# A new order of the steps of one iteration on four engines of a software-pipelined attention phase

### What is the reference?

```python
x = x + tanh(g_xattn[0]) * L0_xattn(layernorm(x), ctx, ctx)        # 16 heads, softmax attention
x = x + tanh(g_ffn[0])   * L0_ffn(layernorm(x))                    # relu(fc + low rank)^2, then proj
x = x + tanh(g_xattn[1]) * L1_xattn(ctx, layernorm(x))             # pairwise distances, alignment by DTW
x = x + tanh(g_ffn[1])   * L1_ffn(layernorm(x))                    # gelu MLP on ternary weights
# x, ctx: (32, 256, 256) float32
```

### Which lines change?

Steps are put in another order in the `iteration` functions of TensorE, ScalarE, VectorE and GpSimd. No step is added, taken away or altered, and no buffer is changed.

```diff
--- before.py
+++ after.py
@@ -601,32 +601,34 @@
                     scores2(i, 2, 4)
                 if there(z):
                     out_proj(z)
+                if there(i):
+                    scores2(i, 4, 6)
                 if there(a):
                     queries(a)
                 if there(i):
+                    scores2(i, 6, 8)
                     values(i, 0)
-                    scores2(i, 4, 6)
                 if there(s):
                     values_proj(s)
-                if there(i):
-                    scores2(i, 6, 8)
+                if there(y):
+                    turn_y(y)
                 if there(s):
                     scores1(s, 6, 8)
                 if first:
                     turn_fc(0, W_B, 3), turn_low(0, W_C, 4)
-                if there(y):
-                    turn_y(y)
-                if there(z):
-                    turn_xh2(z)
                 if there(i):
                     values(i, 1)
+                    scores2(i, 8, 10)
                 if there(y):
                     turn_half(y)
+                if there(z):
+                    turn_xh2(z)
+                if there(y):
                     products(y)
                 if there(z):
                     low_rank(z)
                 if there(i):
-                    scores2(i, 8, 10)
+                    scores2(i, 10, 12)
                 if there(s):
                     scores1(s, 8, 10)
                 if first:
@@ -636,7 +638,7 @@
                 if there(z):
                     fc(z, 0)
                 if there(i):
-                    scores2(i, 10, 12)
+                    scores2(i, 12, 14)
                 if there(s):
                     scores1(s, 10, 12)
                 if first:
@@ -644,16 +646,14 @@
                 if there(z):
                     fc(z, 1)
                 if there(i):
-                    scores2(i, 12, 14)
-                if there(s):
-                    scores1(s, 12, 14)
-                if there(i):
                     values(i, 2)
                     scores2(i, 14, 16)
                 if there(s):
+                    scores1(s, 12, 14)
+                if there(z):
+                    fc(z, 2)
+                if there(s):
                     scores1(s, 14, 16)
-                if there(z):
-                    fc(z, 2)
                 if there(i):
                     values(i, 3)
                 if there(s):
@@ -814,46 +814,47 @@
                 first = at(i, -1)
                 if first:
                     put_proj(0), put_proj(1), put_proj(2), put_proj(3)
+                if there(i):
+                    exps(i, 4, 6)
                 if there(a):
                     qh_copy(a)
                 if there(i):
+                    exps(i, 6, 8)
                     copy_group(i, 0)
-                    exps(i, 4, 8)
+                if there(s):
+                    values_copy(s)
                 if there(y):
                     yT_copy(y)
-                if there(s):
-                    values_copy(s)
-                if there(z):
-                    xh2_copy(z)
+                if there(a):
+                    middle_part(a, "q_rem", qr, qp, "q_parts_mid")
+                if there(i):
+                    copy_group(i, 1)
                 if there(y):
                     half_copy(y)
-                if there(a):
-                    middle_part(a, "q_rem", qr, qp, "q_parts_mid")
-                if there(i):
-                    copy_group(i, 1)
+                if there(z):
+                    xh2_copy(z)
+                if there(i):
+                    exps(i, 8, 10)
+                if there(y):
+                    distance(y)
+                if there(z):
+                    low_copy(z)
+                if there(i):
+                    exps(i, 10, 12)
                 if there(ct):
                     ctx_high(ct)
-                if there(y):
-                    distance(y)
-                if there(z):
-                    low_copy(z)
-                if there(i):
-                    exps(i, 8, 10)
                 if there(z):
                     relu(z, 0)
                 if there(i):
-                    exps(i, 10, 12)
+                    exps(i, 12, 14)
                 if there(z):
                     square(z, 0)
                     relu(z, 1)
                 if there(i):
-                    exps(i, 12, 14)
-                if there(z):
-                    square(z, 1)
-                if there(i):
                     copy_group(i, 2)
                     exps(i, 14, 16)
                 if there(z):
+                    square(z, 1)
                     relu(z, 2)
                     square(z, 2)
                 if there(i):
@@ -1051,10 +1052,10 @@
                     x_low(a)
                 if there(y):
                     low_squares(y, 3)
+                if there(s):
+                    maxima(s, 0, 2)
                 if there(a):
                     k_remainder(a)
-                if there(s):
-                    maxima(s, 0, 2)
                 if there(nx):
                     x_stats(nx)
                 if there(s):
@@ -1074,29 +1075,29 @@
                     v.tensor_scalar(ln_v[:, c], ln_mv[:, c, 1], EPS, None, ALU.add).then_inc(e["ln_var"], 1)
                 if there(s):
                     maxima(s, 4, 6)
+                if slots:
+                    w("ln_rstd", norms(i, 1), 2 * NB + 5)
+                if there(y):
+                    ln3(y)
                 if there(z):
                     residual1(z)
                     aggregate(2, 3)
                     c = slice(2 * T, 3 * T)
                     w("ln_rstd", norms(i, 0), 2 * NB + 5)
                     v.tensor_scalar(ln_v[:, c], ln_mv[:, c, 1], EPS, None, ALU.add).then_inc(e["ln_var"], 1)
-                if slots:
-                    w("ln_rstd", norms(i, 1), 2 * NB + 5)
-                if there(y):
-                    ln3(y)
                 if there(a):
                     q_remainder(a)
                 if there(z):
                     w("ln_rstd", norms(i, 2), 2 * NB + 5)
                     ln2(z)
+                if there(y):
+                    y_low(y)
+                if there(s):
+                    maxima(s, 6, 8)
+                if there(z):
+                    low_half(z)
                 if there(nx):
                     ln1(nx)
-                if there(y):
-                    y_low(y)
-                if there(z):
-                    low_half(z)
-                if there(s):
-                    maxima(s, 6, 8)
                 if there(z):
                     low_rank_half(z)
                 if there(s):
@@ -1109,10 +1110,11 @@
                     low_squares(z, 0)
                 if there(s):
                     maxima(s, 12, 14)
+                if there(s):
+                    maxima(s, 14, 16)
                 if there(z):
                     low_squares(z, 1)
                 if there(s):
-                    maxima(s, 14, 16)
                     split_max(s)
                 if there(z):
                     low_squares(z, 2)
@@ -1179,10 +1181,10 @@
                 if there(a):
                     parts(a, "k_parts", kr, kp)
                 rstd(i)
-                if there(z):
-                    x1_rstd(i, z)
                 if there(y):
                     halves(y)
+                if there(z):
+                    x1_rstd(i, z)
                 if there(a):
                     parts(a, "q_parts", qr, qp)
                 if there(z):
```

More of the change, by code:

```diff
@@ L616, in iteration @@
                     turn_fc(0, W_B, 3), turn_low(0, W_C, 4)
+                if there(i):
+                    values(i, 1)
+                    scores2(i, 8, 10)
                 if there(y):
-                    turn_y(y)
+                    turn_half(y)
                 if there(z):
                     turn_xh2(z)
-                if there(i):
-                    values(i, 1)
                 if there(y):
-                    turn_half(y)
                     products(y)
@@ L653, in iteration @@
                 if there(s):
-                    scores1(s, 14, 16)
+                    scores1(s, 12, 14)
                 if there(z):
                     fc(z, 2)
+                if there(s):
+                    scores1(s, 14, 16)
                 if there(i):
@@ L819, in iteration @@
                 if there(i):
+                    exps(i, 6, 8)
                     copy_group(i, 0)
-                    exps(i, 4, 8)
+                if there(s):
+                    values_copy(s)
                 if there(y):
                     yT_copy(y)
-                if there(s):
-                    values_copy(s)
-                if there(z):
-                    xh2_copy(z)
-                if there(y):
-                    half_copy(y)
                 if there(a):
@@ L833, in iteration @@
                     copy_group(i, 1)
-                if there(ct):
-                    ctx_high(ct)
```

(14 more changed lines are left out.)

### Where does the old version spend its time?

How to read it: one execution, slowest core, us unless ns; L and a number is a source line. 1 busy time by engine, 2 the same in 40 slices (tenths; PEclk the granted TensorE clock), 3 DMA queues, 4 the chain that set the end, 5 groups by cost and what they waited for, 6 DMA issues and landing times. The chain is left out here.

```text
span 1791.5 us, 37525 instructions
## 1 busy us (share of the span) xinstructions
PE 1369.3 (76%) x11461; PEld 1064.1 (59%) x11461; DVE 1488.4 (83%) x4194; ACT 1145.1 (64%) x2463; POOL 644.3 (36%) x1094
## 2 busy tenths in 40 slices
PE   4799999999999999999999984233232005898996
PEld 3588888888888888888888764000000003566664
DVE  7678888888888887888878753999998998999995
ACT  4477777777777777777777752243334003999997
POOL 3233343433434334343343323100000003777785
PEclk8899999999999999999999996555555556999999
DMA  6444544445444454444444312222220003223221
GB/s 175 116 139 128 152 127 131 130 125 149 127 133 131 124 147 127 133 134 124 143 127 139 82 42 57 71 60 61 57 41 6 0 0 93 67 95 101 89 78 48
DMA packets 322942, 179.56 MB, mean 100 GB/s; under 512 B 93793, under 2 KB 318193, under 8 KB 322802
## 3 DMA queue, kind: packets, MB, share of 16 engines
q1 hardware_dynamic: 322802, 178.07, 35.6%
HBM read 122.91 MB, written 50.33 MB: 97 GB/s over the span
## 5 line engine op out<-in xcount | busy, mean ns | idle before, releaser
L741 ACT ACTIVATE pts<-s 128x512 f32<-128x512 f32 x512 | 281.7, 613 | 85.9 <-PE s L484 85.9
L1035 DVE TENSOR_REDUCE nmax<-s 128x2 f32<-128x512 f32 x512 | 327.3, 681 | 7.7 <-PE s L467 6.5
L1148 POOL TENSOR_TENSOR r<-rl 128x512 f32<-128x512 f32 x128 | 133.1, 1040 | 224.6 <-ACT rl L771 181.7
L467 PE MATMUL s<-kst,qst 96*128 96x256 bf16 x1024 | 164.2, 276 | 22.4 <-DMA qst<-q_parts_dram 9.7
L484 PE MATMUL s<-qst,kst 128*128 128x256 bf16 x1024 | 158.0, 276 | 1.4 <-ACT pts L741 0.8
L1426 PE MATMUL gate<-diag,one 128*128 128x512 f16 x35 | 21.2, 607 | 172.0 <-DVE left L1517 172.0
L771 ACT ACTIVATE rl<-wb,fscl 128x256 f32<-128x256 f32 x256 | 108.0, 477 | 64.7 <-PE wb L570 64.7
L566 PE MATMUL wb<-x2l,wfcT 128*128 128x256 f32 x512 | 143.4, 302 | 0.7 <-ACT dd L793 0.7
L498 PE MATMUL oacc<-pts,vw 128*32 128x256 f32 x2048 | 137.9, 387 | 1.3 <-ACT pts L741 1.2
L567 PE MATMUL wb<-x2h,wfcT 128*128 128x256 f32 x512 | 132.6, 281 | 0.0
L433 PE MATMUL wb<-wprT,r2l 128*128 128x256 f32 x512 | 129.3, 292 | 2.8 <-DVE r2l L1004 2.8
(11 more groups left out here) (304 smaller groups left out, 4629.8 us busy)
## 6 DMA issues: line engine op xcount, KB each, us to landing
kst<-k_parts_dram SPq DMA_DIRECT2D x384, 64.0 KB, 2.6
qst<-q_parts_dram SPq DMA_DIRECT2D x384, 64.0 KB, 2.4
k_parts_dram<-kp SPq DMA_DIRECT2D x32, 384.0 KB, 5.2
q_parts_dram<-qp SPq DMA_DIRECT2D x32, 384.0 KB, 3.1
xin<-in_x_dram SPq DMA_DIRECT2D x32, 256.0 KB, 3.1
cT_raw<-in_ctx_T_dram SPq DMA_DIRECT2D x32, 256.0 KB, 5.4
xres<-in_x_dram SPq DMA_DIRECT2D x32, 256.0 KB, 4.6
cin<-in_ctx_dram SPq DMA_DIRECT2D x32, 256.0 KB, 4.7
```

The lines of the kernel that those rows point to most:

```text
L467: last = pe.matmul(s1[h % 2][:, t, :], qst[b.p][0:MAXROW, h, t * P:t * P + P], kst[b.p][0:MAXROW, h, :], start=True, stop=True)
L741: act.activation(pt[h % (2 * HPG)], s2[h % 2][:], ACT.Exp).then_inc(e["expd"], 1)
L1035: v.tensor_reduce(nmax[:, T * h:T * h + T], s1[h % 2][:], AX.X, ALU.max, negate=True)\
L1148: pool.tensor_tensor(r2[:], rl[:, k % 2], rl[:, k % 2], ALU.mult)\
```

### How fast was the old version?

| | |
|---|---|
| median of 3 runs | 1793.43 us (1792.62 to 1795.61) |
| profiled execution, its own time | 1793.27 us |
| its span | 1791.5 us |
| TensorE (PE) busy | 1369.3 us, 76% |
| weight load (PEld) busy | 1064.1 us, 59% |
| VectorE (DVE) busy | 1488.4 us, 83% |
| ScalarE (ACT) busy | 1145.1 us, 64% |
| GpSimd (POOL) busy | 644.3 us, 36% |
| PE busy from 500 to 700 us | 197.45 us, granted clock 1.00 |
| DVE busy from 500 to 700 us | 164.07 us |
| ACT busy from 500 to 700 us | 146.57 us |

### Faster or slower?

The edit hardly moved the run time (-0.25%).

The changed kernel takes 1789.09 us (median of 8 runs, 1786.88 to 1791.17) beside 1793.39 us before: ratio 0.9975, 95% interval 0.9964 to 0.9986. It is faster by 4.3 us, where 20 us had been forecast. The profiled execution spans 1788.8 us against 1791.5 us.

What follows compares the result with a forecast made beforehand. TensorE was taken to set the pace in the attention phase: 0.39 + 0.3 + 0.2 - 0.2 = 0.7 us an iteration, times about 30 = 20 us, so 1793.4 - 20 = 1773 us, range 1762 to 1789.

Steps and rivals of the forecast that it cites:

- less some start and end, times about 30: Whole attention phase: 0.7 us an iteration, less some start and end, times about 30, gives 20 us, all on the path.
- xhat2's transposes: TensorE, each iteration: their wait for VectorE goes, as values(1), two heads of scores2 and the small transpose cover it; 0.39 us.
- the pair of first scores behind proj: TensorE's scores1 group: maxima(0, 2) ahead of k_remainder frees its score bank some 0.7 us earlier; wins 0.3 us an iteration.
- fc's low-rank product: TensorE's first one waits 0.37 us for lowt, whose copy on ScalarE moves earlier; half counted, 0.2 us an iteration.
- a new wait for the last maxima: Before the maxima's transpose: two reductions take 1.28 us, values(3) alone covers 1.07 us; costs about 0.2 us an iteration.
- The strongest way to a slower end: Each iteration: proj and the small transpose wait 1.1 us together for low_squares(1) and y_low; 1806 us; chance of slower 0.10.

### Why was the prediction wrong?

First scores are those of which VectorE takes the row maxima, second scores those of which ScalarE takes the exponentials; a values block multiplies four heads of exponentials with the values. s is the part of an iteration's work that runs one batch ahead and forms the first scores, z the part one batch behind, which norms x1 (xhat2) and runs fc, and y the part two batches behind, which norms x2, turns it and forms the distances.

**Main cause.** The change shortens each full iteration of the attention phase from 31.88 to 31.42 us, 11 us over the 24 steps from batch 5 to batch 29, and gives most of that back where the pipeline fills and drains. With the order of before kept in the first and last iterations alone, the kernel took 1780.5 us, 11.0 us under before, where the change as it is took 1789.1 us, 4.3 us under before. The medians of before differ by 1.8 us between the two series, so the ends are worth 6.7 to 8.5 us. That is about half of the 15.7 us by which the forecast gain of 20 us was missed. The other half is the gain of a full iteration, 0.46 us where 0.7 us were forecast: 7.2 us over 30 iterations.

**The step that failed: "less some start and end, times about 30".** The prediction took the gain of a full iteration times 30 and treated the ends as neutral, without a reason. They are not, for steps that hide a wait in a full iteration are missing there. The traces show two places.

- The new order turns the row norms ahead of xhat2 (the norm of x1), and that small transpose waits for the low part of y's norm, which VectorE computes behind the norm of x1. In a full iteration TensorE has one values block and four heads of scores between y's transposes and the small one. In the last iteration with an xhat2 it has none of them, and waits 3.5 us at the small transpose, where before it waited 0.6 us, with xhat2 ready behind it. This iteration takes 2.5 us more from y's transposes to the low-rank products.
- The new order puts the second scores of heads 4 to 7 ahead of the first values block. In the first iteration without queries TensorE waits 1.9 us there for exponentials, which ScalarE runs behind a copy that waits for a DMA. This iteration takes 31.3 us instead of 29.8 us.

There waits for other engines set the time, not TensorE's amount of work: 133.3 us instead of 128.6 us from batch 29's maxima to the last norm of y. The fill is 2.1 us longer. In it the low-rank products wait 1.5 us for the copy of xhat2, 0.8 us before, as no distance products stand between, and the second scores come early there too; and for 3.4 us TensorE's granted clock was at its lower level, where the output projection took 2.68 us instead of 1.51 us. How much each place costs by itself was not tried.

**The gain of an iteration, 0.7 us forecast, 0.46 us measured.** The forecast added up 0.39 us for xhat2's transposes, 0.3 us for the pair of first scores behind proj, 0.2 us for fc's low-rank product, and took off 0.2 us for a new wait for the last maxima. Here is the time from the start of each group of matmuls to the start of the next on TensorE's timeline, mean of 20 iterations, in us:

| place | before | changed | difference |
|---|---|---|---|
| y's and xhat2's transposes | 0.770 + 0.585 | 0.437 + 0.359 | -0.56 |
| first scores1 pair behind proj | 0.744 | 0.450 | -0.29 |
| first fc block (lowt) | 1.696 | 1.280 | -0.42 |
| last values, then the maxima's transpose | 1.006 + 0.041 | 1.419 + 0.072 | +0.44 |
| distance products, then low_rank | 1.736 | 1.894 | +0.16 |
| all other groups | | | +0.22 |

- That xhat2's transposes no longer wait was right, and so was the size, 0.39 us: the interval ahead of the first of them falls from 0.43 to 0.11 us, the one behind it from 0.17 to 0.11 us. The other 0.17 us of this row is the neighbour: from the last of them to a values block it took 0.20 us, to the distance products it takes 0.03 us.
- The exchange on VectorE, the first maxima ahead of the keys' remainder, was right in kind and size: 0.3 us forecast. Alone in the kernel of before it took the step from 31.88 to 31.57 us and the time from 1791.6 to 1781.5 us. Of the change as it stands it is the one part that pays in time: the change without this exchange took 1796.8 us, 2.8 us over the 1794.0 us of before in the same series.
- The wait of fc for lowt, the intermediate result of its low-rank term, went as a whole, 0.42 us, where half was counted.
- The new wait at the maxima's transpose was foreseen, at 0.2 us. It is 0.41 us: besides the 1.29 us of the two reductions, 0.43 us pass from the issue of the last scores pair to their start and 0.24 us from their end to the transpose, and neither was counted. With the last two pairs of first scores put back in front, the step fell by only 0.11 us (1786.9 us beside 1791.6): the wait moved into the last of these pairs, which then takes 0.90 us instead of 0.61 us. VectorE's reductions set the pace there.
- Not foreseen was 0.16 us before the low-rank products. xhat2's transposes now stand closer to them, and the low half of xhat2 on VectorE (x2l) ends 0.07 us before their first weight load, 1.08 us before. That this is the cause is read from the times and was not tried.
- Not foreseen either was what neighbours cost. A pair of score heads takes 0.53 to 0.54 us up to a values block that follows it, 0.36 to 0.45 us up to anything else. Before, one of four values blocks followed scores; now three do. Less the 0.17 us won behind xhat2's transposes, 0.05 us an iteration are left of all other groups.

So the sum is 0.39 + 0.29 + 0.42 - 0.44 - 0.16 - 0.05 = 0.45 us: the term for the new wait was half of what it is, two terms were missing, and the term for lowt, too small by as much, made up for part of it. That the forecast of this sum was not further off is partly luck.

**The strongest way to a slower end** that was named was that in every iteration proj would wait for GpSimd's squares (low_squares) and the small transpose for the low part of y. It did not come about in the full iterations: each half of proj takes 1.96 to 1.97 us, 1.96 us before, and the small transpose 0.11 us. The second half of it did come in the last ones, about 2.5 us in the last iteration with an xhat2.

The trace bears out how the page Perfetto Trace Analysis of the Trainium skill, in Optimization Strategy, would have one search: find the gaps on the engine that sets the pace and make what they wait for come sooner. Doing this for one gap won 10 us. The same section says that a kernel can have several regimes, in which the most-contended engine changes. The trace agrees: TensorE is busy for 197.90 of 200 us from 500 to 700 us, and for 4.55 of 8 us from 1060 to 1068 us, and the order that fits the first costs time in the second.

### What carries over to other kernels?

In a software pipeline an order is judged in three places: full iterations, fill and drain. Steps that hide a wait in the middle may be absent at the ends, and an engine that runs in order then stands before the waiting step with ready work behind it; an unrolled pipeline can keep another order there. So list, for each step moved, which of the steps that now cover its wait are missing in the first and last iterations. Try the parts of a reordering alone: one exchange of two steps here won 10 us by itself, while all the rest together lost 2.8 us. And ask of a wait that vanishes in one place which engine's work it measured; if that work stays where it was, the wait turns up at the next place that needs it.

### What did the runs show of the hardware?

In iterations 30 to 32 of the changed kernel the norm of x1 (ln2, two operations of VectorE) takes 1.67 us where it takes 0.74 us in a full iteration. GpSimd's subtraction for the context products runs at the same time. DVE timeline, then POOL timeline:

```profile
1070.36 1.67 DVE L945 TENSOR_SCALAR xh<-x,ln_mv,ln_y 128x256 f32<-128x256 f32 x2 [0.82 <-POOL ln_y L1166]
```

```profile
1070.29 1.26 POOL L1144 TENSOR_TENSOR cDl<-cD_raw,cDh 128x512 fp32r<-128x512 f32 x1
```

The tile view gives the duration of one such operation from 1000 to 1100 us (minimum, median and maximum in ns, of two operations in each of three iterations), first in the changed kernel:

```profile
L945 DVE TENSOR_SCALAR xh<-x,ln_mv,ln_y x6: 401/873/1359, 1010.3 to 1071.6; 128x256 f32<-128x256 f32 x6
```

and with the ends in the order of before, where the row norms' small operations lie between:

```profile
L1119 DVE TENSOR_SCALAR xh<-x,ln_mv,ln_y x6: 404/409/412, 1006.0 to 1061.8; 128x256 f32<-128x256 f32 x6
```

The Trainium skill, page SBUF — State Buffer, section Who interferes with whom, says that VectorE and GpSimd share a pair of ports as an exclusive lock: a single-source VectorE operation in its two-port mode that comes second stands still until GpSimd's instruction is done. The trace agrees that the second stands still: in each of the three iterations the first of the two operations takes 1.34 to 1.36 us instead of 0.40 to 0.41 us, begun 0.07 us after GpSimd's and ended 0.15 us after it. In which mode it ran no run here shows. The overlap comes about because GpSimd's row norm operations, moved ahead of x1's power, no longer stand between that power and the subtraction, and no batch is left whose queries' parts would stand there. It is a share of the drain's loss, at most 0.95 us in each of these three iterations; by itself it was not tried.

TensorE's clock was at its lower level in parts of the drain. This is the window of 6 us around the small transpose of iteration 32 (columns as above, the clock behind the busy times):

```profile
1068.00:1074.00 6.00, 2.20 (x10) 1.86 (x11) 3.59 (x9) 1.13 (x3) 2.93 (x8) 0.50 0.00 1
```

The granted clock there is 0.50, that is 1.2 of 2.4 GHz, after 3.75 us without a matmul. The products that follow start 0.21 to 0.22 us apart, against 0.12 us in a full iteration. The kernel before has the same in this iteration, after a wait of 4.17 us. In iteration 31 both have 3.4 us at the lower level: in the changed kernel the distance products take 3.04 us, 1.86 us before, and in the kernel before a values block takes 1.86 us instead of 1.00 us. So in the drain the clock hardly parts these two. The kernel with the old ends has no such stretch in iteration 31, so some 1 us of its shorter drain may be the clock.

In the fill it does part them. The changed kernel has a granted clock of 0.50 from 91.4 to 94.8 us, after a wait of 1.41 us for the maxima, and the output projection there takes 2.68 us, 1.51 us before. Of the other kernels only the one with the last two pairs of first scores put back in front shows this stretch; both have the new order in the fill and the exchange on VectorE.
